# A cross network with gathered rows on one core: other last-layer chunks, and the next group's rows written between two operand loads

### What is the reference?

```python
e = stack([tbl_f[ids[:, f]] for f in range(39)], axis=1)      # (1024, 39, 32), gathered rows, float32
conv1 = einsum('bid,bjd,ijk->bkd', e, e, W1)                  # k = 128
hidden1, final1 = conv1[:, :64], conv1[:, 64:]
conv2 = einsum('bid,bjd,ijk->bkd', e, hidden1, W2)            # k = 128
z = sum over d of concat([final1, conv2])                     # (1024, 192)
h = relu(concat([z, dense_ctx]) @ W_top1 + b_top1)            # 208 -> 512
h = relu(h @ W_top2 + b_top2)                                 # 512 -> 256
y = h @ W_top3                                                # 256 -> 1
```

### What was edited?

The table of chunks becomes two tables: `PAIRS`, the chunks of `conv2` and `final1`, and `TOPS`, those of the top network. The first eight groups make two chunks of four in place of one of eight; the last four make two `PAIRS` of two with a shared top. The early chunks are done from iteration 5 on in place of 9, groups 8 to 15 at 17 to 20 in place of 17 to 23. In iteration 32 the last layers come ahead of `gram`. SyncE's write of the rows of group k+1 moves from ahead of the operand loads of group k to between the third and the fourth of them. An addition of two weight tensors moves from group 6 to group 2 on VectorE. The gathers stay as they are: 128 indices each, ten to a group.

```diff
-    CHUNKS = [(0, 8), (8, 16), (16, 24), (24, 28), (28, 32)]
-    NM = 2 + MC1 + MC2 + 1
+    NM = MC1 + MC2 + 1
+    def conv2_count(c):
+        return 2 * c + NM * sum(b <= PAIRS[c][0] for a, b in TOPS)
+    def mlp_count(c):
+        return 2 * sum(b <= TOPS[c][1] for a, b in PAIRS) + NM * c
...
             for k in range(NK):
                 if k == 0:
                     write_rows(sp, 0)
-                if k > 0 and k + 1 < NK:
-                    write_rows(sp, k + 1)
                 sp.wait_ge(s_x[k % NX], written(k))
                 if k >= NO:
                     sp.wait_ge(s_z, 2 * NP * (k - NO + 1))
                 for n, (first, step) in enumerate(SHIFTS):
+                    if n == 3 and 0 < k < NK - 1:
+                        write_rows(sp, k + 1)
                     sp.dma_start(op[:, k % NO, n, :], plane(k, first, step)).then_inc(s_op[k % NO][n], 16)
...
-                if k == 6:
+                if k == 2:
                     dve.wait_ge(s_w1f, 32)
...
                 if k < NK:
                     transpose_x(k)
                     main(k, (3, 4))
+                else:
+                    behind(NK)
                 if k > 0:
                     gram(k - 1, 0)
                     gram(k - 1, 1)
...
-                behind(k)
+                if k < NK:
+                    behind(k)
             behind(NK + 1)
...
-CONV2_AT = [
-    [(9, 0, 5), (10, 5, 10), (11, 10, 15), (12, 15, 20)],
-    [(17, 0, 5), (18, 5, 10), (19, 10, 15), (20, 15, 20)],
-    [(25, 0, 10), (26, 10, 20)],
-    [(29, 0, 20)],
-    [(33, 0, 20)],
-]
-CONV2_ENDS = [12, 20, 26, 29, 33]
-FINAL1_AT = [13, 21, 27, 30, 33]
-MLP1_AT = [14, 22, 27, 30, 33]
-MLP2_AT = [15, 23, 28, 31, 33]
+PAIRS = [(0, 4), (4, 8), (8, 16), (16, 24), (24, 28), (28, 30), (30, 32)]
+TOPS = [(0, 4), (4, 8), (8, 16), (16, 24), (24, 28), (28, 32)]
+CONV2_AT = [[(5, 0, 20)], [(9, 0, 20)], [(17, 0, 10), (18, 10, 20)], [(25, 0, 10), (26, 10, 20)], [(29, 0, 20)], [(32, 0, 20)],
+            [(33, 0, 20)]]
+CONV2_ENDS = [at[-1][0] for at in CONV2_AT]
+FINAL1_AT = [6, 10, 19, 27, 30, 32, 33]
+MLP1_AT = [6, 10, 19, 27, 30, 33]
+MLP2_AT = [7, 11, 20, 28, 31, 33]
```

More of the change, by code:

```diff
@@ L138, in in_chunk, with in_top @@
         def in_chunk(c):
-            a, b = CHUNKS[c]
-            return (a % RING) * G, (b - a) * G
+            a, b = PAIRS[c]
+            top = max(a0 for a0, b0 in TOPS if a0 <= a)
+            return (a % RING) * G, (b - a) * G, a * G, (a - top) * G
+        def in_top(c):
+            a, b = TOPS[c]
+            return a * G, (b - a) * G
         def write_rows(engine, k):
@@ L187, in _ @@
                     write_rows(sp, 1)
-            sp.wait_ge(s_fc, NM * len(CHUNKS))
+            sp.wait_ge(s_fc, 2 * len(PAIRS) + NM * len(TOPS))
             sp.dma_start(out.rearrange("b o -> o b"), y_sb).then_inc(s_out, 16)
@@ L270, in copy_pg @@
                     if j == 0:
-                        for c, (a, b) in enumerate(CHUNKS):
+                        for c, (a, b) in enumerate(PAIRS):
                             if a <= k - RING < b:
-                                act.wait_ge(s_fin, NM * c + 2)
+                                act.wait_ge(s_fin, conv2_count(c) + 2)
                     src = bank_G[(NF * k + j) % 2][:, 0:(t1 - t0) * G4 * F].rearrange("p (s f) -> p f s", f=F)
@@ L280, in copy_pg, with finished @@
                     last.then_inc(s_pgc, 1)
-            def finished(c, n):
-                act.wait_ge(s_fin, NM * c + n + 1)
+            def finished(n):
+                act.wait_ge(s_fin, n + 1)
                 return bank_C[n % 2]
             def end_conv2(c):
-                at, n = in_chunk(c)
-                copy(c2_sb[:, 0:n], finished(c, 0)[0:K2, 0:n]).then_inc(s_fc, 1)
+                _, n, _, place = in_chunk(c)
+                copy(c2_sb[:, place:place + n], finished(conv2_count(c))[0:K2, 0:n]).then_inc(s_fc, 1)
             def end_final1(c):
-                at, n = in_chunk(c)
-                col = CHUNKS[c][0] * G
-                b = finished(c, 1)
+                _, n, col, _ = in_chunk(c)
+                b = finished(conv2_count(c) + 1)
                 copy(f1_sb[0:FIN1, col:col + n // 2], b[0:FIN1, 0:n // 2])
@@ L297, in end_mlp1 @@
             def end_mlp1(c):
-                at, n = in_chunk(c)
+                col, n = in_top(c)
                 if c == 0:
@@ L301, in end_mlp1 @@
                 for m in range(MC1):
-                    nc.scalar.activation(r1[:, m, 0:n], finished(c, 2 + m)[:, 0:n], ACT.Relu, bias=bt1_sb[:, m:m + 1]).then_inc(s_fc, 1)
+                    nc.scalar.activation(r1[:, m, 0:n], finished(mlp_count(c) + m)[:, 0:n], ACT.Relu, bias=bt1_sb[:, m:m + 1]).then_inc(s_fc, 1)
             def end_mlp2(c):
-                at, n = in_chunk(c)
-                col = CHUNKS[c][0] * G
+                col, n = in_top(c)
                 for m in range(MC2):
-                    nc.scalar.activation(r2[:, m, 0:n], finished(c, 2 + MC1 + m)[:, 0:n], ACT.Relu, bias=bt2_sb[:, m:m + 1]).then_inc(s_fc, 1)
-                copy(y_sb[:, col:col + n], finished(c, NM - 1)[0:1, 0:n]).then_inc(s_fc, 1)
+                    nc.scalar.activation(r2[:, m, 0:n], finished(mlp_count(c) + MC1 + m)[:, 0:n], ACT.Relu,
+                                         bias=bt2_sb[:, m:m + 1]).then_inc(s_fc, 1)
+                copy(y_sb[:, col:col + n], finished(mlp_count(c) + NM - 1)[0:1, 0:n]).then_inc(s_fc, 1)
             def behind(k):
-                for c, (a, b) in enumerate(CHUNKS):
+                for c, (a, b) in enumerate(PAIRS):
                     if k == CONV2_ENDS[c]:
@@ L316, in behind @@
                         end_final1(c)
[L317 to L320, removed]
+                    for t, (a0, b0) in enumerate(TOPS):
+                        if b0 == b and k == MLP1_AT[t]:
+                            end_mlp1(t)
+                        if b0 == b and k == MLP2_AT[t]:
+                            end_mlp2(t)
             for k in range(NK + 1):
@@ L374, in main, with copied @@
                     last.then_inc(s_main, 1)
+            def copied(n):
+                if n > 0:
+                    pe.wait_ge(s_fc, n)
             def conv2(c, fields):
-                at, n = in_chunk(c)
+                at, n, _, _ = in_chunk(c)
+                bank = bank_C[conv2_count(c) % 2]
                 if fields[0] == 0:
@@ L380, in conv2 @@
                         pe.wait_ge(s_w2, 16)
-                    else:
-                        pe.wait_ge(s_fc, NM * c)
-                    pe.wait_ge(s_pgc, NF * CHUNKS[c][1])
+                    copied(conv2_count(c) - 1)
+                    pe.wait_ge(s_pgc, NF * PAIRS[c][1])
                 for f in fields:
-                    last = matmul(bank_C[0][0:K2, 0:n], w2f[:, f, :], pq[:, f, at:at + n], f == 0, f == ILO - 1)
+                    last = matmul(bank[0:K2, 0:n], w2f[:, f, :], pq[:, f, at:at + n], f == 0, f == ILO - 1)
                 if fields[-1] == ILO - 1:
@@ L389, in final1 @@
             def final1(c):
-                at, n = in_chunk(c)
+                at, n, _, _ = in_chunk(c)
+                bank = bank_C[(conv2_count(c) + 1) % 2]
                 if c == 0:
                     pe.wait_ge(s_const, 2)
+                copied(conv2_count(c))
                 for f in range(THIRD):
                     for h in range(2):
-                        last = matmul(bank_C[1][64 * h:64 * h + FIN1, 0:n // 2], w1f[:, f, :],
+                        last = matmul(bank[64 * h:64 * h + FIN1, 0:n // 2], w1f[:, f, :],
                                       gq[:, f, at + h * n // 2:at + (h + 1) * n // 2], f == 0, f == THIRD - 1)
                 last.then_inc(s_fin, 1)
-            def copied(c, n):
-                pe.wait_ge(s_fc, NM * c + n)
             def mlp1(c):
-                at, n = in_chunk(c)
-                col = CHUNKS[c][0] * G
+                col, n = in_top(c)
                 if c == 0:
@@ L408, in mlp1 @@
                     cols = slice(m * P, (m + 1) * P)
-                    copied(c, max(2, 1 + m))
-                    matmul(bank_C[m % 2][:, 0:n], wt1c_sb[:, cols], c2_sb[:, 0:n], True, False)
-                    matmul(bank_C[m % 2][:, 0:n], wt1f_sb[:, cols], f1_sb[:, col:col + n], False, True).then_inc(s_fin, 1)
+                    bank = bank_C[(mlp_count(c) + m) % 2]
+                    copied(mlp_count(c) + max(0, m - 1))
+                    matmul(bank[:, 0:n], wt1c_sb[:, cols], c2_sb[:, 0:n], True, False)
+                    matmul(bank[:, 0:n], wt1f_sb[:, cols], f1_sb[:, col:col + n], False, True).then_inc(s_fin, 1)
             def mlp2(c):
-                at, n = in_chunk(c)
+                col, n = in_top(c)
+                second, third = mlp_count(c) + MC1, mlp_count(c) + MC1 + MC2
                 for m in range(MC2):
+                    bank = bank_C[(second + m) % 2]
                     for kc in range(MC1):
                         if m == 0:
```

(17 more changed lines are left out.)

### What did one profiled run look like?

One profiled execution on the slowest core, in us unless ns is written; L12 is line 12 of the kernel. 1 busy time (PEld: TensorE's weight loads), 2 busy tenths in 40 slices (PEclk: granted clock), 3 DMA queues, 4 the chain that ended last, 5 costly groups with the idle time before them and its releaser, 6 DMA issues.

```text
span 497.3 us, 7057 instructions
## 1 busy us (share of the span) xinstructions
PE 420.2 (85%) x2304; PEld 220.9 (44%) x2304; DVE 292.0 (59%) x454; ACT 286.3 (58%) x915; POOL 314.5 (63%) x324
## 2 busy tenths in 40 slices
PE   0043578798778899899999999999999999999967
PEld 0001133343333255455554545555546555565556
DVE  3342537666677777667666767857666865756000
ACT  1002066658545577566776666677677664667742
POOL 4777777777777777777777777777777774000000
PEclk9998599979988899999999999999999999999979
DMA  8573778888788898888888888888788887760000
GB/s 241 116 201 85 189 205 249 218 230 239 208 211 233 225 257 225 229 233 241 226 223 244 227 238 246 242 229 238 230 241 225 256 230 216 243 221 3 0 1 0
DMA packets 43931, 99.64 MB, mean 200 GB/s; under 512 B 9803, under 2 KB 21973, under 8 KB 43766
## 3 DMA queue, kind: packets, MB, share of 16 engines
q1 hardware_dynamic: 32002, 90.37, 61.6%
q0 software_dynamic: 10240, 5.26, 8.3%
q10 hardware_dynamic: 1652, 3.56, 2.6%
HBM read 90.76 MB, written 8.39 MB: 199 GB/s over the span
## 4 chain that ended last, share of the span: by engine, by line
POOL 47%; PE 28%; issue 15%; DMA 4%; ACT 3%; SPq 1%; DVE 0%; ACTq 0%
POOL gath L160 47%; PE bank_H L336 12%; PE bank_C L336 10%; PE bank_G L336 5%; DMA xh<-xs_d 2%; DMA gath<-in_table,ids_sb 1%; PE bank_T L343 1%; ACT gq L235 1%; ACT pq L235 1%; SPq L182 1%; DMA base_sb<-in_base 1%; PE bank_X L351 1%; ACT xblk L235 0%; ACT top L235 0%; ACT hx L235 0%
## 5 line engine op out<-in xcount | busy, mean ns | idle before, releaser
L160 POOL DMA_INDIRECT gath<-in_table,ids_sb x320 | 314.3, 982 | 102.2 <-issue 97.2
L212 DVE TENSOR_TENSOR z<-op 117x512 f32<-117x512 f32 x448 | 281.7, 695 | 156.5 <-issue 102.1
L336 PE MATMUL bank_H<-z,w1s 117*64 117x512 f32 x896 | 230.4, 638 | 62.6 <-DVE z L212 62.1
L336 PEld LDWEIGHTS bank_H<-z,w1s 117*64 117x64 f32 x896 | 56.5, 141 | 166.2 <-issue 102.8
L336 PEld LDWEIGHTS bank_G<-xblk,hx 128*103 128x103 f32 x512 | 68.7, 171 | 51.8 <-issue 34.9
L235 ACT ACTIVATE hx<-bank_T 128x512 f32<-128x512 f32 x32 | 19.3, 602 | 118.1 <-PE bank_T L343 108.3
L336 PE MATMUL bank_G<-xblk,hx 128*103 128x156 f32 x512 | 85.2, 310 | 0.9 <-ACT hx L235 0.7
L235 ACT ACTIVATE gq<-bank_G 39x156 f32<-39x156 f32 (+5 forms) x288 | 80.3, 279 | 3.3
L235 ACT ACTIVATE xblk<-bank_X 32x156 f32<-32x156 f32 x256 | 74.3, 290 | 2.2
L235 ACT ACTIVATE pq<-bank_G 64x240 f32<-64x240 f32 (+1 forms) x192 | 64.5, 336 | 6.6 <-PE bank_G L336 2.5
L336 PE MATMUL bank_C<-pq,w2f 128*128 128x256 f32 (+1 forms) x200 | 38.5, 350 | 2.4 <-ACT gq L235 2.4
(11 more groups left out here) (19 smaller groups left out, 70.2 us busy)
## 6 DMA issues: line engine op xcount, KB each, us to landing
op<-xs_d SPq DMA_DIRECT2D x160, 468.0 KB
gath<-in_table,ids_sb POOLq DMA_INDIRECT x320
xh<-xs_d SPq DMA_DIRECT2D x32, 156.0 KB
xs_d<-gath SPq DMA_DIRECT2D x32, 140.0 KB
xs_d<-gath SPq DMA_DIRECT2D x32, 100.0 KB
w2f<-in_w ACTq DMA_DIRECT2D x1, 1280.0 KB, 8.9
wt_sb<-in_wt ACTq DMA_DIRECT2D x1, 512.0 KB, 11.5
xs_d<-gath SPq DMA_DIRECT2D x32, 15.0 KB
```

The source lines that it names most:

```text
L160: pool.indirect_dma_start(out=gath[:, k % NG, j, :], out_offset=None, in_=table, in_offset=bass.IndirectOffsetOnAxis(ap=ids_sb[:, k, j:j + ...
L212: nc.vector.tensor_tensor(z[:, n, cols], op[:, k % NO, a, cols], op[:, k % NO, b, cols], ALU.mult).then_inc(s_z, 1)
L336: return nc.tensor.matmul(dst, lhsT, rhs, start=first, stop=last)
```

### What were the times without the change?

| What | Before |
|---|---|
| Time, median of 3 runs | 501.45 us (500.46 to 501.55) |
| Time of the profiled execution | 499.06 us |
| Its span | 497.3 us |
| PE busy | 420.2 us (85%) |
| POOL busy | 314.5 us (63%) |
| DVE busy | 292.0 us (59%) |
| ACT busy | 286.3 us (58%) |
| DMA, moved over the span | 99.64 MB, mean 200 GB/s |
| Chain that ended last | POOL 47%, PE 28%, issue 15%, DMA 4% |

### What was predicted before the run?

Gathers pace the kernel up to group 22, then TensorE limits it. 501.45 − 7 (earlier operands) − 0.5 (tail) = 494 us; predicted 494.0 us, range 488.5 to 499.5, chance of faster 0.83.

### Faster or slower?

The edit cost 2.0% of the run time.

The change makes the kernel slower: 511.36 us (median; 509.86 to 513.8) against 501.50 us, a ratio of 1.0202 with a 95% interval of 1.0158 to 1.0247 (whether by more than 2% is not settled). The span of the profiled execution is 512.0 us against 497.3 us. The profiled execution after (513.8 us) is the slowest of its runs, and the one before (499.06 us) is faster than any of the timed runs before, so the spans are 14.7 us apart where the medians are 9.9 us apart.

The account below looks back on a forecast made before the run.

Parts of the forecast that it names:

- The tail, counted as 0 to 1 us of gain: At the end, conv2 and final1 of four groups take 6.33 + 1.74 us; moving half ahead of gram gains 0 to 1.
- Operands earlier by 6 to 7 us: In the gather-bound part, moving three planes ahead of the write saves 6 to 7 us; group 22's xh lands near 330.
- The gathers keep their pace.: Up to group 22, the 320 gathers stay at 1.29 us each, 12.9 us a group, 314.3 us of work.
- The sum of both for the order: Earlier operands with gathers at unchanged pace: some 7 us are kept once TensorE is the limit, from about group 25.
- Early chunks worth nothing by themselves: The earlier chunks of groups 0 to 7 only fill waits and gain nothing by themselves.
- The strongest way to the other side: Early planes still queued when gathers land, write and xh gain nothing, doubled weight loads add 3 us: 504 us; slower 0.10.

### Why was the prediction wrong?

The main cause is the end of the kernel. The last four groups' `conv2` and `final1` were split in two, with the first half put ahead of the last gram. With that chunk made whole again and everything else of the change kept, the kernel took 499.94 us in place of 511.36; the kernel before took 501.3 to 501.5 us. Of these 11.4 us the traces show 9.1 behind the start of group 31, the last group (45.5 us against 36.4). Of the 17.4 us between the forecast of 494.0 and the measured 511.36 us, 11.9 are this tail (11.4 lost in place of 0.5 gained) and 5.5 the rest (with the last chunk whole 1.5 gained in place of 7).

**The tail, counted as 0 to 1 us of gain.** This step failed. It read the old chunk's 6.33 us for 40 `conv2` matmuls of 128 columns as a cost that halves with the columns. More than half of that row ran at half clock (the granted clock was 0.67 from 480 to 485 us). At the full clock the same 40 matmuls stood in the trace of the kernel before, some 40 us earlier:

```profile
441.09 4.63 PE L336 MATMUL bank_C<-pq,w2f 128*128 128x128 f32 x40
```

With 64 columns they took 4.58 us, as much as with 128: at both widths the weight loads, which are the same, set the time (they were busy 4.6 us in the row of 128 columns, and with the first half moved behind gram, at the full clock, 4.89 of the 5 us from 490 to 495). The Trainium skill says in "TensorE: Matmul & The Clock Gate", section "LDWEIGHTS (loading the stationary operand)", that a load's time goes by the columns of the weights; its formula gives, as an estimate, about 107 ns for 128, and the pace in the trace at the full clock, 4.58 us / 40 = 115 ns a matmul, agrees nearly (the record of a single load is 192 ns long, as the records overlap). So halving the columns saves nothing, and the first half adds 5.3 of its 6.15 us to the path between the transposes and gram, where there was little to cover: a wait of 0.69 us for ScalarE.

The other part was not counted at all. Behind the first half TensorE waits for ScalarE's last copies; then the granted clock falls to 0.50 at 494.3 us, 1.9 us into the second half, and stays there up to 508.0 us, through most of the top network. The second half took 10.1 us where the whole chunk had taken 8.1, and the top network behind it 1.8 us longer than before. With the wait filled by unused matmuls the clock stayed at 1.00, the second half fell from 10.1 to 6.3 us, and the kernel took 505.08 us. With the split kept, but the first half moved behind gram, where it covers the copies, the kernel took 503.95 us. So, of the 11.4 us that the split costs, the place of the first half and the clock behind it make 7.4 us, and the clock alone 6.3 us (the two overlap and do not add). What is left for the second pass over the weights is 4.0 us by the times (503.95 − 499.94, each known to about 1.7 us) and 1.9 us by the stretch behind the start of the last group (38.3 − 36.4), the only part in which these two kernels differ; nearer than 2 to 4 us it is not shown.

**Operands earlier by 6 to 7 us.** Nearly right as a mechanism: from landed gathers to landed `xh`, where TensorE last waits for it, took 17.0 us before (group 22) and 12.1 us after (group 24, forecast about 25), 4.9 us less. But the gathers themselves had landed later: SyncE's write of the rows of group 23 began at 328.0 us in place of 319.8, so that the `xh` of group 22, forecast to land near 330 us, was issued only at 331.2.

**"The gathers keep their pace."** This step failed too. The same gathers were busy 323.4 us in place of 314.3, and the last was issued near 425 us in place of 416. In the kernel after, a stretch of the timeline shows how (VectorE's and GpSimd's lines only):

```profile
234.41 1.29 DVE L224 TENSOR_TENSOR z<-op 117x512 f32<-117x512 f32 x2 [1.04 <-issue]
234.54 1.38 POOL L172 DMA_INDIRECT gath<-in_table,ids_sb  x1 [0.30 <-issue]
...
236.08 2.54 DVE L224 TENSOR_TENSOR z<-op 117x512 f32<-117x512 f32 x4 [0.38 <-DMA op<-xs_d]
236.22 1.36 POOL L172 DMA_INDIRECT gath<-in_table,ids_sb  x1 [0.31 <-issue]
...
237.89 0.94 POOL L172 DMA_INDIRECT gath<-in_table,ids_sb  x1 [0.30 <-issue]
```

VectorE starts anew at 234.41 and 236.08; the gather that begins just after takes 1.38 and 1.36 us in place of 0.94. A VectorE product takes 0.69 us, so the first one ends near 235.10 and the gather 0.82 us later, at 235.92; the second pair gives 236.77 and 237.58. Counted over the instructions of the trace, 74 of the 320 gathers took over 0.99 us, 67 of them beside a new start of VectorE, and nine in ten of the 74 ended 0.813 to 0.820 us after the end of some VectorE instruction. Of the 64 gathers that no VectorE instruction overlapped, one was slow. As the operand planes now land in two batches, three ahead of the write of the next rows and two behind it, VectorE stops and starts more: it waited for planes 55 times in place of 31. With VectorE made to wait for all five planes, the gathers were busy 310.4 us with the DMA order unchanged, and the kernel took 506.57 us even with the split tail; with the write put back, and the same tail, it took 510.89.

The Trainium skill states a rule that fits, in "SBUF — State Buffer", section "Who interferes with whom": a VectorE instruction with two SBUF inputs contends with a GpSimd instruction that reads SBUF, over a shared pair of ports that it calls an exclusive lock. These products have two SBUF inputs, and the trace agrees, with 0.4 us and more for a gather that comes just behind a start (1.38 and 1.36 us against 0.94). That the gather's read of its indices is what contends was not tried.

**The sum of both for the order: −7 us forecast, nothing measured.** With the write order alone the kernel took 500.79 us (ratio 1.0001, ±0.003), and with only the write order undone, 510.89 us against 511.36. That the earlier operands and the later gathers cancel is read from the rows of both. With the split tail one run had the earlier operands without the slower gathers, that in which VectorE waited for all five planes, and it took 4.3 us less than with the order undone, just clear of the noise; no run changed one without the other while the tail was whole.

**Early chunks worth nothing by themselves.** It held as far as it was tried: order and early chunks together, with the last chunk whole, made the kernel 0.4% faster (0.08% to 0.74%). Their share was not run alone.

**The strongest way to the other side** named the doubled weight loads and priced them at 3 us; the runs give 2 to 4 us for them, and more for the place and the clock, which it did not have; its other part, that the earlier planes gain nothing, came out for another reason than the queue it named: the gathers slowed down.

### What carries over to other kernels?

Before a chunk at the end is split, look up what the same matmuls take at both widths and at which granted clock; where weight loads set the time, half the columns cost the same, and a part placed on the last chain is paid for but for the wait that it covers (here 5.3 of 6.15 us). Fill a wait at the end with work that is there already: the same half chunk cost 7.4 us less behind gram than ahead of it. When a change makes data land in more portions, look at what else each new start of an engine holds up.

### What did the runs show of the hardware?

A gather on GpSimd that begins just behind a start of VectorE's products is held up: in the kernel after, 69 of the 74 slow gathers ended 0.813 to 0.820 us behind the end of a VectorE instruction. In an unbroken run of products this happens mostly once (of the 68 runs with a slow gather 62 had one, and 6 two): VectorE's products follow each other every 0.63 us and the gathers every 1.25 us, which fits that the two then stay in step until VectorE stops. It is the number of VectorE's starts, told here by its waits for operand planes, and not its busy time (290.4 to 292.8 us), that goes with the gathers' busy time. In the eight kernels measured here VectorE waited 26, 31, 34, 43, 50, 55, 55 and 58 times for operand planes, and the gathers were busy 310.4, 314.3, 315.2, 319.1, 322.3, 323.4, 324.1 and 325.8 us, in the same order.

The granted clock stayed at 0.50 from 495 to 505 us in the kernel after, though TensorE was busy 5.00 of the first 5 us and 4.50 of the next; in the kernel before it came back to 0.99 within the chunk. Why it stayed was not tried.

Four kernels that are the same up to group 31 (the kernel after, and those with the last chunk whole, with the first half behind gram and with the wait filled) began that group at 466.48, 462.77, 467.62 and 464.79 us in their traces: the part ahead of it differs by 5 us from one execution to the next.
